# Layer borders of a graph network: fewer whole-array operations, batch norm folded into weights, the table's columns projected first

## What was changed

The table's columns are projected first and copied by ScalarE; the other columns follow and are copied by VectorE, the self term straight into ACC. X becomes ready in two ranges of tiles (16 and 9). In layers 0 and 1 the division is put on per-node factors; the bias of layer 0 and its ReLU go into the copy of the transposed nodes, the bias of layer 1 and beta of layer 4 are added to X. Batch norm sums the tiles on VectorE and the partitions on TensorE; in layer 3 its scale and beta are put on the next layer's weights, so that the nodes are transposed before the variance is known. The output is stored in three DMAs instead of two.

```diff
+        SPLIT = 16
+        RANGES = [(0, SPLIT), (SPLIT, TILES)]
+        COLS = [[(0, WT + 2)]] * 3 + [[(0, 2 * D), (2 * D, 4 * D)]] * 2 + [[(0, D), (D, 2 * D)]]
+        PER = [512 // (c[0][1] - c[0][0]) for c in COLS]
+        GROUPS = [-(-TILES // k) for k in PER]
...
+        TABLE_ENDS = [[2, 3, 4]] * 3 + [[4, 6, 7]] * 2 + [[2, 3, 4]]
...
+            def project(part, k):
+                c0, c1 = COLS[n][part]
+                i = part * GROUPS[n] + k
+                last = min((k + 1) * PER[n], TILES) - 1
+                e.wait_ge(sem("xT_copied"), n * TURNS + last // 4 + 1)
+                if i >= 2:
+                    before = i - 2
+                    if before < GROUPS[n]:
+                        e.wait_ge(sem("table_copied"), TBASE[n] + before + 1)
+                    else:
+                        e.wait_ge(sem("proj_copied"), DBASE[n] + before - GROUPS[n] + 1)
+                for t in range(k * PER[n], last + 1):
+                    o = (t - k * PER[n]) * (c1 - c0)
+                    mm = e.matmul(B[2 + i % 2][:, o:o + c1 - c0], XT[:, t * P:(t + 1) * P], WAUG[n][:, c0:c1], start=True, stop=True)
+                mm.then_inc(sem("proj_on_pe"), 1)
...
+            early = n != 4 and n != 0
+            e.wait_ge(sem("x_ready"), 2 * n + 1)
+            for k in range(TURNS_FIRST):
+                turn(k)
+            if n == 4:
+                pe_variance(e)
+            if n == 0:
+                e.wait_ge(sem("x_ready"), 2)
+            for k in range(FIRST[n] if early else 0):
+                project(0, k)
+            e.wait_ge(sem("x_ready"), 2 * n + 2)
+            for k in range(TURNS_FIRST, TURNS):
+                turn(k)
             if n == 0:
                 e.wait_ge(sem("weights_ready"), 1)
-            for k in range(PROJ[n]):
-                last = min((k + 1) * PER[n], TILES) - 1
-                e.wait_ge(sem("xT_copied"), n * TURNS + last // 4 + 1)
-                if k >= 2:
-                    e.wait_ge(sem("proj_copied"), PBASE[n] + k - 1)
-                for t in range(k * PER[n], last + 1):
-                    o = (t - k * PER[n]) * WIDE[n]
-                    mm = e.matmul(B[2 + k % 2][:, o:o + WIDE[n]], XT[:, t * P:(t + 1) * P], WAUG[n][:, :], start=True, stop=True)
-                mm.then_inc(sem("proj_on_pe"), 1)
+            if n == 4:
+                e.wait_ge(sem("weights_scaled"), 1)
+            for k in range(FIRST[n] if early else 0, GROUPS[n]):
+                project(0, k)
+            for part in range(1, len(COLS[n])):
+                for k in range(GROUPS[n]):
+                    project(part, k)
...
+
+            def turned(k):
                 e.wait_ge(sem("xT_on_pe"), n * TURNS + k + 1)
                 w = (min(4 * k + 4, TILES) - 4 * k) * P
-                e.activation(XT[0:D, k * 4 * P:k * 4 * P + w], B[k % 2][0:D, 0:w], ACT.Copy).then_inc(sem("xT_copied"), 1)
+                e.activation(XT[0:D, k * 4 * P:k * 4 * P + w], B[k % 2][0:D, 0:w], ACT.Relu if n == 1 else ACT.Identity,
+                             bias=BCOL[:, 0:1] if n == 1 else 0.0).then_inc(sem("xT_copied"), 1)
...
+            def table(k):
+                t0, t1 = k * PER[n], min((k + 1) * PER[n], TILES)
+                w = COLS[n][0][1]
+                e.wait_ge(sem("proj_on_pe"), PBASE[n] + k + 1)
+                bank = B[2 + k % 2][:, 0:(t1 - t0) * w].rearrange("p (t w) -> p t w", w=w)
+                e.activation(TB[:, t0:t1, 0:w], bank, ACT.Copy).then_inc(sem("table_copied"), 1)
+
+            early = n != 4 and n != 0
+            for k in range(TURNS_FIRST):
+                turned(k)
+            if n == 4:
+                e.wait_ge(sem("bn_var"), 1)
+                e.activation(BCOL[:, 4:5], BCOL[:, 3:4], ACT.Sqrt).then_inc(sem("bn_root"), 1)
+            for k in range(FIRST[n] if early else 0):
+                table(k)
+            for k in range(TURNS_FIRST, TURNS):
+                turned(k)
+            for k in range(FIRST[n] if early else 0, GROUPS[n]):
+                table(k)
 
...
-            for k in range(PROJ[n]):
-                e.wait_ge(sem("proj_on_pe"), PBASE[n] + k + 1)
+            w = COLS[n][-1][1] - COLS[n][-1][0]
+            for k in range(GROUPS[n] if KINDS[n] != "A" else 0):
+                i = GROUPS[n] + k
+                e.wait_ge(sem("proj_on_pe"), PBASE[n] + i + 1)
                 t0, t1 = k * PER[n], min((k + 1) * PER[n], TILES)
-                bank = B[2 + k % 2][:, 0:(t1 - t0) * WIDE[n]].rearrange("p (t w) -> p t w", w=WIDE[n])
-                if KINDS[n] == "A":
-                    e.tensor_copy(TB[:, t0:t1, 0:WT], bank[:, :, 0:WT])
-                    e.tensor_copy(AS[:, t0:t1], bank[:, :, WT])
-                    e.tensor_copy(KF[:, t0:t1, 0:1], bank[:, :, WT + 1:WT + 2]).then_inc(sem("proj_copied"), 1)
-                elif KINDS[n] == "B":
-                    e.tensor_copy(TB[:, t0:t1, :], bank[:, :, 0:2 * D])
-                    e.tensor_copy(KF[:, t0:t1, :], bank[:, :, 2 * D:3 * D])
-                    e.tensor_copy(ROOT[:, t0:t1, :], bank[:, :, 3 * D:4 * D]).then_inc(sem("proj_copied"), 1)
+                bank = B[2 + i % 2][:, 0:(t1 - t0) * w].rearrange("p (t w) -> p t w", w=w)
+                if KINDS[n] == "B":
+                    e.tensor_copy(KF[:, t0:t1, :], bank[:, :, 0:D])
+                    e.tensor_copy(ACC[:, t0:t1, 0:D], bank[:, :, D:2 * D]).then_inc(sem("proj_copied"), 1)
                 else:
-                    e.tensor_copy(TB[:, t0:t1, 0:D], bank[:, :, 0:D])
-                    e.tensor_copy(KF[:, t0:t1, :], bank[:, :, D:2 * D]).then_inc(sem("proj_copied"), 1)
-            e.wait_ge(sem("proj_copied"), PBASE[n + 1])
+                    e.tensor_copy(KF[:, t0:t1, :], bank[:, :, :]).then_inc(sem("proj_copied"), 1)
+            e.wait_ge(sem("table_copied"), TBASE[n + 1])
+            if KINDS[n] == "A":
+                e.tensor_copy(AS[:, :], TB[:, :, WT])
+                v(e.tensor_copy(KF[:, :, 0:1], TB[:, :, WT + 1:WT + 2]))
+            else:
+                e.wait_ge(sem("proj_copied"), DBASE[n + 1])
...
-            e.memset(ACC[:, :, :], 0.0)
+            if KINDS[n] != "B":
+                e.memset(ACC[:, :, :], 0.0)
...
-            v(e.tensor_tensor(X[:, :, :], T1[:, :, :], per_node(NV[:, 3, :]), ALU.mult))
+            for t0, t1 in RANGES:
+                e.tensor_tensor(X[:, t0:t1, :], T1[:, t0:t1, :], NV[:, 3, t0:t1].unsqueeze(2).to_broadcast([P, t1 - t0, D]),
+                                ALU.mult).then_inc(sem("x_ready"), 1)
...
+            if n in (1, 4):
+                v(e.tensor_tensor(X[:, :, :], X[:, :, :], per_feat(ROW[:, {1: 1, 4: 5}[n], :]), ALU.add))
+            e.wait_ge(sem("sums_added"), (n + 1) * NG)
+            if n < 2:
+                z, r = ACC[:, :, D], NV[:, 1, :]
...
-                v(e.tensor_tensor(T1[:, :, :], ACC[:, :, 0:D], per_node(nv(6)), ALU.mult))
-                v(e.tensor_tensor(T2[:, :, :], TB[:, :, 0:D], per_node(nv(7)), ALU.mult))
-                v(e.tensor_tensor(T1[:, :, :], T1[:, :, :], T2[:, :, :], ALU.add))
-                v(e.tensor_tensor(T1[:, :, :], T1[:, :, :], per_node(nv(2)), ALU.mult))
-                v(e.tensor_tensor(T1[:, :, :], T1[:, :, :], per_feat(ROW[:, n, :]), ALU.add))
-                if n == 0:
-                    v(e.tensor_scalar(X1[:, :, :], T1[:, :, :], 0.0, None, ALU.max))
-                else:
+                v(e.tensor_tensor(nv(6), nv(6), nv(2), ALU.mult))
+                v(e.tensor_tensor(nv(7), nv(7), nv(2), ALU.mult))
+                for t0, t1 in RANGES:
+                    wide = lambda k: NV[:, k, t0:t1].unsqueeze(2).to_broadcast([P, t1 - t0, D])
+                    e.tensor_tensor(T1[:, t0:t1, :], ACC[:, t0:t1, 0:D], wide(6), ALU.mult)
+                    v(e.tensor_tensor(T2[:, t0:t1, :], TB[:, t0:t1, 0:D], wide(7), ALU.mult))
+                    if n == 0:
+                        e.tensor_tensor(X1[:, t0:t1, :], T1[:, t0:t1, :], T2[:, t0:t1, :], ALU.add).then_inc(sem("x_ready"), 1)
+                    else:
+                        v(e.tensor_tensor(T1[:, t0:t1, :], T1[:, t0:t1, :], T2[:, t0:t1, :], ALU.add))
+                if n == 1:
                     layernorm(e, v, 0)
...
-                v(e.tensor_copy(T1[:, :, :], ACC[:, :, 0:D]))
-                for i in range(2):
-                    v(e.tensor_tensor(T2[:, :, :], per_node(ACC[:, :, D + 1 + i]), per_feat(WES[:, 2 + i * D:2 + (i + 1) * D]), ALU.mult))
-                    v(e.tensor_tensor(T1[:, :, :], T1[:, :, :], T2[:, :, :], ALU.add))
+                for i, (so_far, term) in enumerate([(ACC[:, :, 0:D], T1), (T1[:, :, :], T2)]):
+                    v(e.tensor_tensor(term[:, :, :], per_node(ACC[:, :, D + 1 + i]), per_feat(WES[:, 2 + i * D:2 + (i + 1) * D]), ALU.mult))
...
                 l = n - 3
-                v(e.tensor_tensor(T1[:, :, :], ACC[:, :, 0:D], ROOT[:, :, :], ALU.add))
-                v(e.tensor_scalar(T1[:, :, :], T1[:, :, :], 0.0, None, ALU.max))
```

(125 more changed lines are left out.)

## The program it belongs to

```python
N, E, D = 3125, 100000, 64
def gat(x, W, a_src, a_dst, b):            # layers 0 and 1, self loops added to the edges
    h = x @ W
    e = leaky_relu((h @ a_src)[src] + (h @ a_dst)[dst], 0.2)
    w = exp(e - segment_max(e, dst)[dst])
    return segment_sum(w / segment_sum(w, dst)[dst] * h[src], dst) + b
x1 = relu(gat(x, W1, ...)); x = layernorm(x + gat(x1, W2, ...))
x = layernorm(x + moment_attention(x, edge_attr))            # layer 2
y = x
for l in range(2):                                           # layers 3 and 4
    k, q, v = y @ Wk[l] + bk[l], y @ Wq[l] + bq[l], y @ Wv[l] + bv[l]
    msg = sigmoid(k[dst] + q[src]) * v[src]
    y = relu(segment_sum(msg, dst) + y @ Ws[l] + bs[l] + bias[l])
    mean = y.mean(0); var = ((y - mean) ** 2).mean(0)
    y = (y - mean) * rsqrt(var + 1e-5) * gamma[l] + beta[l]
x = layernorm(x + y)
h = relu(concat([x[dst], x[src] - x[dst]]) @ W1.T + b1)      # layer 5
x = layernorm(x + segment_max(h @ W2.T + b2, dst))           # 0 where a node has no edge
```

## Where the time went without the edit

| what | value |
| --- | --- |
| median time of 3 runs | 6499.74 us (6499.3 to 6502.49) |
| the profiled execution | 6510.32 us, its span 6508.5 us |
| GpSimd (POOL) busy | 4586.9 us, 70% of the span |
| chain that ended last | POOL 70%, issue 22%, DVE 3%, PE 2%, DMA 1% |
| TensorE (PE) busy | 4606.3 us, 71% |
| VectorE (DVE) busy | 3876.3 us, 60% |
| ScalarE (ACT) busy | 1946.4 us, 30% |

### Its profile

The page is one execution under the profiler, slowest core; times in us unless marked ns, Lnnn a source line. Parts: engine busy times, 40 slices in busy tenths (PEclk is TensorE's granted clock), DMA queues, the critical chain, the costliest instruction groups (busy, mean ns, idle before and its releaser), DMA issues.

```text
span 6508.5 us, 170113 instructions
## 1 busy us (share of the span) xinstructions
PE 4606.3 (71%) x45208; PEld 3921.5 (60%) x45209; DVE 3876.3 (60%) x12912; ACT 1946.4 (30%) x3386; POOL 4586.9 (70%) x4710
## 2 busy tenths in 40 slices
PE   3997984799895479989745556665556664778786
PEld 2776974677795357779735555554555553445454
DVE  6777653677664433366554445554444555888998
ACT  2996100699210069911000000000000001222222
POOL 1777777577777577777747777747777774777773
PEclk8665555566555555555555555555555555565665
DMA  2222543222454322245446666646666663555554
GB/s 62 53 53 66 129 115 89 54 52 54 100 128 98 67 53 57 57 109 128 110 118 183 188 190 194 196 137 181 185 188 193 196 198 78 119 120 126 126 127 85
DMA packets 823718, 775.16 MB, mean 119 GB/s; under 512 B 373126, under 2 KB 641019, under 8 KB 823289
## 3 DMA queue, kind: packets, MB, share of 16 engines
q10 hardware_dynamic: 395135, 339.57, 19.2%
q0 software_dynamic: 150704, 209.25, 17.1%
q1 hardware_dynamic: 277450, 221.07, 10.4%
HBM read 550.93 MB, written 220.83 MB: 119 GB/s over the span
## 4 chain that ended last, share of the span: by engine, by line
POOL 70%; issue 22%; DVE 3%; PE 2%; DMA 1%; DVEq 0%; ACT 0%; ACTq 0%; SPq 0%; POOLq 0%
POOL SH L324 59%; POOL G L324 11%; PE bank L1107 1%; PE bank L1096 0%; DMA tab_d<-TB 0%; DVE T L945 0%; DMA SH<-tab_d,SRCI 0%; PE rows L620 0%; PE rows L1176 0%; DMA held_d<-SH 0%; DMA FLD<-rec_d,CVI 0%; PE bank L604 0%; DVE OEF L733 0%; DVE T L1247 0%; DVE T L1243 0%
## 5 line engine op out<-in xcount | busy, mean ns | idle before, releaser
L324 POOL DMA_INDIRECT SH<-tab_d,SRCI x3910 | 3828.2, 979 | 1488.3 <-issue 1190.1
L620 PE MATMUL rows<-G,OEF 128*128 128x68 f32 x5280 | 1224.3, 424 | 333.4 <-ACT G L688 274.4
L620 PE MATMUL rows<-MSG,OEF 128*128 128x64 f32 x3520 | 854.0, 424 | 818.2 <-DVE MSG L764 816.2
L620 PEld LDWEIGHTS rows<-G,OEF 128*128 128x128 f32 x5280 | 1159.0, 329 | 399.3 <-issue 379.8
L620 PEld LDWEIGHTS rows<-MSG,OEF 128*128 128x128 f32 x3520 | 783.7, 328 | 874.2 <-issue 821.7
L733 DVE TENSOR_SCALAR OEF<-iotab,FLD 128x128 f32<-128x128 bf16 x4400 | 1154.9, 341 | 13.0 <-ACT FLD L543 11.6
L324 POOL DMA_INDIRECT G<-tab_d,SRCI x782 | 750.5, 960 | 306.1 <-issue 238.1
L726 DVE TENSOR_TENSOR ACC<-ACC,rows 128x68 f32 (+1 forms) x1320 | 295.1, 224 | 1013.9 <-PE rows L620 706.4
L604 PE MATMUL bank<-KS,OT 128*128 x7920 | 589.4, 237 | 223.7 <-DVE OT L402 180.2
L697 ACT ACTIVATE SG<-PR 128x256 f32<-128x256 f32 x440 | 183.2, 416 | 1779.8 <-SPq L347 1516.9
L604 PEld LDWEIGHTS bank<-KS,OT 128*128 128x128 bf16 x7920 | 527.3, 130 | 293.3 <-issue 269.9
(11 more groups left out here) (314 smaller groups left out, 4607.5 us busy)
## 6 DMA issues: line engine op xcount, KB each, us to landing
G<-held_d ACTq DMA_DIRECT2D x440, 256.0 KB
held_d<-SH SPq DMA_DIRECT2D x392, 256.0 KB
G<-held_d ACTq DMA_DIRECT2D x660, 136.0 KB
ROWB<-rows_d ACTq DMA_DIRECT2D x660, 128.0 KB
held_d<-SH SPq DMA_DIRECT2D x588, 136.0 KB
SH<-tab_d,SRCI POOLq DMA_INDIRECT x3910
G<-held_d ACTq DMA_DIRECT2D x220, 128.0 KB
held_d<-G SPq DMA_DIRECT2D x196, 128.0 KB
```

Of the source, the lines that this page charges most:

```text
L324: e.indirect_dma_start(out=fresh(n, p)[:, q, 0:w], out_offset=None, in_=tabs[n][:, :], in_offset=bass.IndirectOffsetOnAxis(ap=SRCI[:, c:c ...
L620: mm = e.matmul(B[5 + g.par(2)][:, 0:w], OEF[:, g.par(2), q * P:(q + 1) * P], src(g, q), start=(q == 0), stop=(q == Q - 1))
```

## Expected

GpSimd's gathers and its serial waits for tables (297.5 us before layers 0 to 4) were taken to bound the kernel. Gains of 5.5, 2, 8.5, 20, 9 and 0.5, given as 43 us together, led to 6456 us, between 6444 and 6470.

## On the chip

The edit hardly moved the run time (-0.3%).

The changed kernel takes 6482.84 us (median of 8, 6473.19 to 6486.5), the kernel before 6500.43 us on the same chip (6494.31 to 6505.51). The ratio is 0.997, with a 95% interval from 0.9961 to 0.998: faster by 17.6 us, where 43 were forecast, and outside the forecast's range. The profiled execution of the changed kernel is its fastest one, 6473.19 us with a span of 6471.4, and that of the kernel before was a long one, so the two traces lie 37 us apart.

A forecast was written before the change was run, and what follows sets the result against it.

The forecast's parts named there:

- half the columns in 8 us between the gated layers: Projection before the second gated layer: half the columns, copied by ScalarE, should take some 8 us instead of 13.23.
- an unchanged way from the table's last copy to the first gather: Border between the gated layers: the time from last table copy to first gather was left at 3.9 us.
- strided reductions at 1.8 us: Batch norm between the gated layers: TensorE's sums (4.91 us) become a strided reduction of about 1.8 and two short products.
- 9 us at the last border: Border before the last layer: loses about 8 us in batch norm and 1 by overlap.
- a last layer that takes back no more than part of 1 us: Last layer: may keep only part of the 1 us overlap gain, since VectorE projects and splits KF later.
- this time is in series: Between layers: everything from last node sum to last table store runs in series, so shortening it shortens the kernel.
- The rival: Gated layers: overlapping later VectorE work slows the gathers of two layers, returning 88 us, about 6545 us; slower had chance 0.03.
- the border ahead of the first gated layer: Border three, before the first gated layer: loses a copy and half the projection, 8.5 us.
- The start and the end: Kernel's start and end: the start, 81.7 us of waiting, barely changes; the end gains 0.5 us.
- the first two borders: Layers 0 to 1: fewer operations and overlap gain 5.5 us; layers 1 to 2: one whole-array operation less, 2 us.
- about 20 us between the gated layers: Border before the second gated layer: the largest cut, from batch norm, scaled weights and a narrower projection, about 20 us.
- the scaled weights at 13.5 us: Border between the gated layers: scaling weights replaces scaling and shifting nodes; weights put at 13.5 us, not 29.

## Afterwards

### Why the forecast was right that the borders count and wrong on what they give

The main cause of the measured outcome is shorter layer borders: from the last node sum of a layer to the first gather of the next the five took 222.4 and 227.1 us in two traces of the kernel before, 192.5 and 195.4 in two of the changed one, some 31 us less. Of these, 13.9 fell between the two gated layers and 8.0 ahead of the first. The table's columns first (half the columns, copied by ScalarE) are about half of that: with the 256-column projection and VectorE's copies put back in these layers, the borders were 43.8 and 40.0 us instead of some 39 and 33, and the kernel gained only 7.0 us on the one before, where the full change, run beside it with its semaphores numbered as before, gained 17.6.

The steps of the forecast that failed are these: half the columns in 8 us between the gated layers (11.3 measured, at half the clock), an unchanged way from the table's last copy to the first gather (6.0 us instead of 3.9), strided reductions at 1.8 us (2.72), 9 us at the last border (1.9), and a last layer that takes back no more than part of 1 us (5.9). Besides, the terms that it names (5.5, 2, 8.5, 20, 9 and 0.5) add up to 45.5 us and not to its 43.

- Right: that this time is in series. GpSimd's gathers took about as long per layer as before (988.6 to 1021.8 us before, 989.4 to 1020.7 after, in the first traces), and what the borders lost the kernel lost, as far as nothing else grew. The rival, gathers of the gated layers slowed by later VectorE work, didn't occur; its price of 44 us for each of two layers was mis-sized too, because it took a row of the chain for the last gather: the gathers of the first layer and of the first gated one differed by 31 us (1021.8 and 990.7).
- Right: the border ahead of the first gated layer, 8.5 us forecast and 8.0 measured, with the projection at a mean clock of 0.96. The start and the end kept their length within 0.7 us.
- Near, but in part by luck: the first two borders. Between layers 0 and 1 the forecast was 5.5 us, and 5.9 is the mean of 3.5 and 8.2 from two pairs of traces, in which the changed kernel's projection met 0.50 and 0.89 of the clock. Between layers 1 and 2 it was 2, because the bias added to X stands in series behind the node sums (that add of 1.82 us does start right behind them, after two short steps); measured were 2.0 and 0.3. There the first product came 3.4 and 3.8 us earlier, but from it to the last copy 10.7 and 13.9 us passed instead of 6.6 and 8.9, at a mean clock of 0.66 and 0.50 instead of 0.89 and 0.64.
- Wrong by size: about 20 us between the gated layers, measured 13.9. The forecast put the scaled weights at 13.5 us after the first whole-array operation, which starts right behind the last node sum; the projection starts at 16.0. The strided reduction, priced at 1.8 us, takes 2.72 and stands there twice, and the ReLU that now reads ACC takes 1.82 instead of 0.99. The forecast gave half the columns 8 us; from the first product to the last copy took 11.3, 10.9 of it products, since they ran at a granted clock of 0.50, and those of the kernel before at 1.00. And it left the way from the last copy to the first gather at 3.9 us; measured 6.0, with the stores closer one behind the other: the first of the three, now with 16 tiles instead of 8, is issued 3.6 us before the last copy instead of 8.7. Those three make 33.2 us where the forecast's make 25.4.
- What the lower clock cost is bounded by runs: with added products that nobody reads, which kept the clock at 1.00, the same projection took 6.21 us instead of 10.89, but the border gained only 1.4, because those products and the stores took the rest, and the kernel nothing (6482.5 us); at three of the other borders they brought the clock only in part (0.63 to 0.67). So half clock explains the size of the projection term, not the whole gap. The narrow projection at half clock replaced a wide one at full clock; at equal clock halving the columns is worth 7.0 us (13.23 against 6.21) or 10.7 (21.58 against 10.89), as it was done 2.3.
- Wrong: about 8 us in batch norm and 1 by overlap at the last border; it gained 1.9. In the first trace of each kernel, the way to the finished X shrank by 4.9 us (36.1 to 31.2), of which the reductions at 2.72 us instead of 1.8 withheld 1.8 and the slower ReLU 0.8; then the table came 1.0 us later instead of earlier, and the first gather another 1.3. The clock is a part of this: from the first product to the last copy took 7.0 us at 0.98 to 1.00 in the kernel before, 10.6 at 0.66 and 13.7 at 0.50 in the two traces of the changed one, whose borders (49.0 and 52.2 us) differ by as much.
- Missed altogether: the last layer became longer. The forecast allowed that it might keep part of a 1 us overlap because VectorE projects and splits KF later; it took 1051.9 and 1056.8 us instead of 1048.0 and 1048.8. Up to the 141st of the layer's 220 groups nothing differs beyond the scatter; the 79 after it take 335 and 337 us instead of 331. Most of them run beside the gathers (in the first trace of the changed kernel the 141st node sum comes 717 us after the layer's first gather, the gathers end at 990 and the node sums at 1052), but VectorE waits in them for ScalarE, 7.9 us in all instead of 3.5, and for none of the transfers. No computation in that loop was changed. With small instructions at the start of the program that move only the place of the loops, the 79 groups took 330.0 us and the layer 1047.7; with a small new tile laid into an unused row, so that all data had its old address, and the loops left where the change put them, the groups still took 335.2. So the place of the loops in the program is shown to be the cause. It shows in one step of each engine's loop, which comes about once in four groups: 146 ns instead of 75 on ScalarE, 226 instead of 106 on VectorE, and 75 and 96 with the loops moved. In one trace with ScalarE's slow step gone and VectorE's left the groups took 333.8 us, so VectorE's place seems to have the larger share. Why the place matters was only argued: the Trainium skill says in "Runtime: NRT & Kernel Launch", section Instruction fetch mechanics, that an engine's instructions are refilled in blocks of 256 and that a branch to one outside the window waits for a fetch. That ScalarE's loop regained its old step when set 256 instructions behind its old place would fit, but it also regained it when set 16 behind, and no run shows a fetch.

The kernel with the loops moved took 6466.9 us, 32 us under the one before, and the one beside it with the addresses restored 6471.7, 27 under it. The last layer explains the difference of the two and not the rest of their lead: their borders were shorter too (186.2 and 189.3 us in all), which is explained only in part, by borders at a higher clock. The borders' 31 us and the last layer's 6 leave about 25, where the medians show 17.6 and, when both kernels were timed again, 23.1. The rest is within the scatter: from trace to trace one kernel's gathers differ by up to 4.5 us in a layer, its borders by up to 3.4. Those last few us are not settled.

### What to carry to other kernels

Price a step on TensorE at the clock it will meet: shortening what stands ahead of it can take away the work after which the higher clock was granted, and then half the columns cost nearly what all did. When the step in series gets shorter, look at what comes next in the chain (here the stores of the table, which landed later the closer they were issued). And where a kernel got longer in a stretch whose code didn't change, compare the steps of its loops with the trace before, and move the loops by some instructions before blaming data or waits.

### What the runs showed of the hardware

- Unbroken products did not by themselves bring the higher clock: 21.58 us of them ran at 0.50 all through. The Trainium skill says in "TensorE: Matmul & The Clock Gate", section What's actually happening, that the engine is throttled by default and "activity releases the throttle"; the border between the gated layers with unread products ahead (1.00) agrees, the same border with the wide products put back (0.50) does not.
- The same code in the same kernel met both levels: 28 products of 67 columns took 6.08 us in one trace and 3.54 in another, at 0.50 and mostly 1.00, and the border was 3.4 us shorter.
- A loop's steps depend on where it stands in the program: 75 or 146 ns for one step of ScalarE, 96 to 107 or 226 for one of VectorE's.
- The first gather between the gated layers came later behind the table's last copy the closer the three stores (16, 8 and 1 tiles) were issued: 3.0 us after it with the first store 7.5 us ahead of that copy, 5.3 to 6.0 with 3.6 us, 7.0 and 8.0 with 2.1 us.
- VectorE took 2.72 us to sum 1536 numbers of a partition with a stride of a row, where 1.82 us do for a whole-array operation of 1600; and the ReLU that reads ACC, whose rows have gaps, took 1.82 us, where on a tile without gaps it had taken 0.99.
